# Expert stage of a two-layer kernel: one half of the expert outputs read back during the last expert's tiles

## What was changed

A token's two outputs are now told apart by expert number: the half of the lower expert is parts[0], that of the higher expert parts[1]. Since tiles are sorted by expert, parts[0] is complete when all tiles of experts 0 to 14 have landed. GpSimd, before it issues scatter k, waits for scatter k - 2 (before: k - 4) and counts it in a semaphore, landed; SyncE waits until that count reaches the last tile of expert 14, and then reads parts[0] in 4 pieces of 1 MB into a tile of its own (firsts). After the last tile it reads parts[1] in 8 pieces as before. VectorE adds the 4 pieces of firsts and then the 8 pieces of parts[1]; ScalarE issues the 8 stores. For each tile VectorE has one more small operation (the larger of the two expert numbers) and a wait for it.

```diff
@@ -2531,6 +2531,7 @@
     N_ALL = N_IN + IC * DIM
     AHEAD, ROWS, YS = 8, 10, 4
     CHUNKS, CT = 8, B * TB // 8
+    FCHUNKS, FT = 4, B * TB // 4
     partr = parts.rearrange("(j l) d -> j l d", j=2)
     outr = out.rearrange("(c t p) d -> c p t d", c=CHUNKS, t=CT)
     with Scope(nc, "exp") as m:
@@ -2541,7 +2542,9 @@
         hT = [m.sb(f"hT{i}", [P, 2, IC, P], F32R) for i in range(2)]
         share = [m.sb(f"share{i}", [P, 2]) for i in range(2)]
         weight = m.sb("weight", [P, TILES])
+        firsts = m.sb("firsts", [P, B * TB, DIM])
         stride = m.sb("stride", [P, 1])
+        later = [m.sb(f"later{i}", [P, 1]) for i in range(2)]
         offset = [m.sb(f"offset{i}", [P, 1]) for i in range(2)]
         target = m.sb("target", [P, TILES], mybir.dt.uint32)
         yout = [m.sb(f"y{i}", [P, DIM]) for i in range(YS)]
@@ -2559,7 +2562,9 @@
         s_stride, s_offset, s_target = m.sem("stride_set"), m.sem("offset_done"), m.sem("target_done")
         s_y, s_yout = m.sem("y_made"), m.sem("y_copied")
         s_put = [m.sem(f"scattered{i}") for i in range(YS)]
-        s_part = [[m.sem(f"part{j}_in{c}") for c in range(CHUNKS)] for j in range(2)]
+        s_part = [m.sem(f"second_in{c}") for c in range(CHUNKS)]
+        s_early = [m.sem(f"first_in{c}") for c in range(FCHUNKS)]
+        s_later, s_landed = m.sem("later_done"), m.sem("landed")
         s_first, s_sum, s_out = m.sem("first_added"), m.sem("summed"), m.sem("stored")
 
         def part(slot, hl, at, n):
@@ -2570,9 +2575,8 @@
             if landed:
                 eng.wait_ge(s_gather[k % AHEAD], 16 * landed)
 
-        def piece(c, j):
-            at = j * CT * DIM
-            held = w[:, c // 2, c % 2, at:at + CT * DIM]
+        def piece(c):
+            held = w[:, c // 2, c % 2, 0:CT * DIM]
             return held.bitcast(F32).rearrange("p (t d) -> p t d", t=CT)
 
         def scattered(eng, k):
@@ -2598,16 +2602,17 @@
                     wait_apart(sp, s_y, end, s_pace)
                     load(e)
                     loaded(e)
+                end = sp.value_load(plan.ends[0:1, EXPERTS - 2:EXPERTS - 1], min_val=1, max_val=TILES)
+                wait_apart(sp, s_landed, end, s_pace)
+                for c in range(FCHUNKS):
+                    lines = partr[0][c * FT * P:(c + 1) * FT * P, :]
+                    sp.dma_start(firsts[:, c * FT:(c + 1) * FT, :],
+                                 lines.rearrange("(t p) d -> p t d", p=P)).then_inc(s_early[c], 16)
                 sp.wait_ge(s_y, TILES)
-                for k in range(TILES - YS, TILES):
-                    scattered(sp, k)
+                sp.wait_ge(s_landed, TILES)
                 for c in range(CHUNKS):
-                    for j in range(2):
-                        lines = partr[j][c * CT * P:(c + 1) * CT * P, :]
-                        sp.dma_start(piece(c, j), lines.rearrange("(t p) d -> p t d", p=P)).then_inc(s_part[j][c], 16)
-                for c in range(CHUNKS):
-                    sp.wait_ge(s_sum, c + 1)
-                    sp.dma_start(outr[c], xs[:, c * CT:(c + 1) * CT, :]).then_inc(s_out, 16)
+                    lines = partr[1][c * CT * P:(c + 1) * CT * P, :]
+                    sp.dma_start(piece(c), lines.rearrange("(t p) d -> p t d", p=P)).then_inc(s_part[c], 16)
                 sp.wait_ge(s_out, 16 * CHUNKS)
 
             @block.gpsimd
@@ -2623,11 +2628,15 @@
                                             bass.IndirectOffsetOnAxis(plan.source[:, k:k + 1], 0)
                                             ).then_inc(s_gather[k % AHEAD], 16)
 
+                def landed(k):
+                    scattered(pool, k)
+                    pool.sem_inc(s_landed, 1)
+
                 def scatter(k):
                     pool.wait_ge(s_yout, k + 1)
                     pool.wait_ge(s_target, k + 1)
-                    if k >= YS:
-                        scattered(pool, k - YS)
+                    if k >= 2:
+                        landed(k - 2)
                     pool.indirect_dma_start(parts, bass.IndirectOffsetOnAxis(target[:, k:k + 1], 0),
                                             yout[k % YS][:, :], None).then_inc(s_put[k % YS], 16)
 
@@ -2637,6 +2646,8 @@
                     if k + AHEAD < TILES:
                         gather(k + AHEAD)
                     scatter(k)
+                landed(TILES - 2)
+                landed(TILES - 1)
 
             @block.scalar
             def _(act):
@@ -2676,6 +2687,9 @@
                         silu(k)
                     if k >= 1:
                         y_out(k - 1)
+                for c in range(CHUNKS):
+                    act.wait_ge(s_sum, c + 1)
+                    act.dma_start(outr[c], xs[:, c * CT:(c + 1) * CT, :]).then_inc(s_out, 16)
 
             @block.vector
             def _(dve):
@@ -2701,7 +2715,11 @@
                                       ALU.add).then_inc(s_weight, 1)
 
                 def choice(k):
-                    dve.scalar_tensor_tensor(offset[k % 2][:, :], rows[k % ROWS][:, DIM + 3:DIM + 4], plan.expertf[:, k:k + 1],
+                    tags = rows[k % ROWS]
+                    dve.tensor_tensor(later[k % 2][:, :], tags[:, DIM + 2:DIM + 3], tags[:, DIM + 3:DIM + 4],
+                                      ALU.max).then_inc(s_later, 1)
+                    dve.wait_ge(s_later, k + 1)
+                    dve.scalar_tensor_tensor(offset[k % 2][:, :], later[k % 2][:, :], plan.expertf[:, k:k + 1],
                                              stride[:, :], ALU.is_equal, ALU.mult).then_inc(s_offset, 1)
 
                 def aim(k):
@@ -2728,13 +2746,15 @@
                         weigh(k)
                         aim(k)
                         inner(k)
+                for c in range(FCHUNKS):
+                    row = xs[:, c * FT:(c + 1) * FT, :]
+                    dve.wait_ge(s_early[c], 16)
+                    dve.tensor_tensor(row, firsts[:, c * FT:(c + 1) * FT, :], row, ALU.add).then_inc(s_first, 1)
                 for c in range(CHUNKS):
                     row = xs[:, c * CT:(c + 1) * CT, :]
-                    dve.wait_ge(s_part[0][c], 16)
-                    dve.tensor_tensor(row, piece(c, 0), row, ALU.add).then_inc(s_first, 1)
-                    dve.wait_ge(s_part[1][c], 16)
-                    dve.wait_ge(s_first, c + 1)
-                    dve.tensor_tensor(row, piece(c, 1), row, ALU.add).then_inc(s_sum, 1)
+                    dve.wait_ge(s_part[c], 16)
+                    dve.wait_ge(s_first, c // 2 + 1)
+                    dve.tensor_tensor(row, piece(c), row, ALU.add).then_inc(s_sum, 1)
 
             @block.tensor
             def _(pe):
```

## The computation

```python
probs = jax.nn.softmax(xt @ Wr.T + bias, axis=-1)
topk_val, topk_idx = jax.lax.top_k(probs, 2)
w = topk_val / (jnp.sum(topk_val, axis=-1, keepdims=True) + EPS)
g = jnp.einsum('th,ehi->tei', xt, Wg)
u = jnp.einsum('th,ehi->tei', xt, Wu)
y = jnp.einsum('tei,eih->teh', jax.nn.silu(g) * u, Wd)
oh = jax.nn.one_hot(topk_idx, E, dtype=x.dtype)
routed = jnp.einsum('tke,tk,teh->th', oh, w, y)
shared = jax.nn.silu(xt @ sWg) * (xt @ sWu) @ sWd
return (routed + shared).reshape(b, s, h)
```

## Baseline

| | us |
|---|---|
| median of 3 runs | 2540.94 |
| the profiled execution, its own time | 2534.64 |
| its span | 2532.9 |
| PE busy in the span | 2267.2 (90%) |
| DVE busy | 1773.7 (70%) |
| ACT busy | 1291.8 (51%) |
| POOL busy | 1352.0 (53%) |

### Profiler output for the unedited kernel

How to read it: one execution, slowest core, us unless ns; L and a number is a source line. 1 busy time by engine, 2 the same in 40 slices (tenths; PEclk the granted TensorE clock), 3 DMA queues, 4 the chain that set the end, 5 groups by cost and what they waited for, 6 DMA issues and landing times. The chain is left out here.

```text
span 2532.9 us, 31998 instructions
## 1 busy us (share of the span) xinstructions
PE 2267.2 (90%) x10784; PEld 1750.5 (69%) x10784; DVE 1773.7 (70%) x3415; ACT 1291.8 (51%) x2254; POOL 1352.0 (53%) x1099
## 2 busy tenths in 40 slices
PE   3699999999999999999685699899899886999993
PEld 2588888888888888888552466566566554777772
DVE  6467676767767676767586698898898896633334
ACT  2255555555555554555466575776766653123331
POOL 0244444444444444444285698997997993243330
PEclk7799999999999999999887799999999998899997
DMA  7555555555554555443436756566465532369846
GB/s 286 210 187 184 186 194 185 190 196 184 181 198 178 193 181 198 176 179 141 166 122 210 239 186 201 185 185 196 160 209 185 187 108 87 117 245 341 339 140 224
DMA packets 148848, 485.09 MB, mean 192 GB/s; under 512 B 24720, under 2 KB 62096, under 8 KB 124880
## 3 DMA queue, kind: packets, MB, share of 16 engines
q1 hardware_dynamic: 141168, 458.30, 51.8%
q0 software_dynamic: 7520, 24.74, 2.8%
HBM read 365.52 MB, written 117.47 MB: 191 GB/s over the span
## 5 line engine op out<-in xcount | busy, mean ns | idle before, releaser
L674 POOL TENSOR_SCALAR att_probs<-att_probs,att_recip 128x512 f32<-128x512 f32 x256 | 179.0, 702 | 370.5 <-DVE att_recip L751 370.5
L1852 POOL TENSOR_TENSOR mix_drive<-mix_du,mix_rows 128x512 f32<-128x512 f32 x256 | 326.6, 1282 | 49.4 <-DMA mix_rows<-bc_d 14.3
L1924 DVE TENSOR_TENSOR_SCAN mix_state<-mix_state,mix_drive 128x512 f32<-128x512 f32 x256 | 312.9, 1222 | 30.7 <-POOL mix_drive L1852 17.8
L593 ACT ACTIVATE att_probs<-att_s,att_bias,att_rq 128x512 f32<-128x512 f32 x256 | 199.9, 781 | 228.3 <-DVE att_bias L747 228.2
L1704 ACT ACTIVATE mix_state<-mix_delta,mix_a 128x512 f32<-128x512 f32 x256 | 175.8, 690 | 228.7 <-DVE mix_drive L1935 187.0
L1837 POOL TENSOR_TENSOR mix_y<-mix_y,mix_drive 128x512 f32<-128x512 f32 x180 | 230.7, 1282 | 45.5 <-DVE mix_drive L1935 45.2
L1613 PE MATMUL mix_down<-mix_wd,mix_hT 128*128 128x512 f32 x512 | 234.0, 600 | 7.4 <-DVE residual_x L1955 7.4
L599 ACT CAST att_pT<-att_pt 128x512 fp32r<-128x512 f32 x256 | 143.6, 590 | 169.6 <-PE att_pt L450 169.5
L746 DVE TENSOR_REDUCE att_nmax<-att_s 128x1 f32<-128x512 f32 x256 | 174.7, 683 | 63.8 <-PE att_s L101 63.6
L787 DVE TENSOR_TENSOR att_pT<-att_pt,att_pT 128x512 fp32r<-128x512 f32 x256 | 170.0, 685 | 62.3 <-ACT att_pT L599 55.4
L99 PE MATMUL att_w<-att_w_qkv,att_cx 128*128 128x256 f32 x512 | 155.8, 304 | 27.7 <-DVE att_w_qkv L733 27.7
(11 more groups left out here) (378 smaller groups left out, 6659.1 us busy)
## 6 DMA issues: line engine op xcount, KB each, us to landing
att_xn<-normT SPq DMA_DIRECT2D x32, 2048.0 KB
mix_gu<-guT SPq DMA_DIRECT2D x64, 1024.0 KB
split_w<-att_expert_w SPq DMA_DIRECT2D x32, 1536.0 KB, 6.4
lead_w<-split_w SPq DMA_DIRECT2D x16, 3072.0 KB, 11.4
att_cx<-ctxT SPq DMA_DIRECT2D x32, 1024.0 KB
mix_rows<-bc_d SPq DMA_DIRECT2D x128, 256.0 KB, 5.0
guT<-att_ffnT SPq DMA_DIRECT2D x32, 512.0 KB, 6.1
mix_wd<-wdT SPq DMA_DIRECT2D x16, 1024.0 KB
```

Source lines behind the costliest of these rows:

```text
L593: act.activation(probs[:, n, :], ps_s[n % 2][:, :], ACT.Exp, bias=bias[:, n:n + 1], scale=rq[:, n:n + 1], accum_out=sums[:, n:n + 1]).then ...
L674: pool.tensor_scalar(probs[:, n, :], probs[:, n, :], recip[:, n:n + 1], 1.0, ALU.mult, ALU.mult).then_inc(s_pn, 1)
L1852: pool.tensor_tensor(drive[q % RING][:, :], du[i % DUS][:, :], rows[g % ROWS][:, 0, :], ALU.mult).then_inc(s_drive, 1)
L1924: dve.tensor_tensor_scan(h[:, :], h[:, :], drive[q % RING][:, :], 0.0, ALU.mult, ALU.add).then_inc(s_scan, 1)
```

## Timing with the edit

New time over old: 0.9965, so close to no change.

The kernel after takes 2530.34 us (median of 6 runs, 2524.05 to 2532.51) against 2539.64 us before (6 runs, 2533.48 to 2541.59): ratio 0.9965, 95% interval 0.9950 to 0.9981, so between about 5 and 13 us faster, 9.3 by the medians.

The account below looks back on a forecast made before the run. The prediction took the kernel behind the last tile to be bound by DMA. From 2540.9 us it took 10.7 us for the half read early, all else at nothing: about 2530 us, range 2526 to 2536.

Parts of the forecast that it names:

- Bytes set the end: Behind the last tile: DMA bounds the stretch, so 4.19 MB less at 391 GB/s takes 10.7 us out.
- The early read is free: Last expert's tiles: DMA is used at 0.14 there, so 4 MB fit in some 12 us.
- VectorE, free after the last tile, adds the half that was read early at no cost: After the last tile: VectorE adds the early half in about 10 us, to about 2501, when the first late piece lands.
- VectorE has its last sum about 15 us after the first late read: At the end: eight more additions of about 1.36 us end near 2512, and the last store can follow by 2516.
- ScalarE's stores: At the end: stores no longer wait for SyncE's issues, but behind full DMA engines this adds nothing.
- Two scatters in flight allow 10 us for a landing: Expert tiles: a scatter lands 2.8 us after issue when DMA is quiet; two deep allows about 10 us.
- its way to a slower kernel: While expert weights are read: one scatter every 6 us over some 35 tiles costs about 32 us, about 2562; slower: 0.07.
- The added small operation of VectorE fits under its idle time: Each tile: the extra operation costs 0.2 to 0.3 us, under an idle time of 1.25 us, so nothing.

## Afterwards

### Why the prediction was right, and which steps missed

The measured time, 2530.34 us, is the predicted 2530 (2540.94 less 10.7), and the main cause of it is the one forecast. That it agrees to half a us is luck: the kernel before, timed again beside the kernel after, took 2539.64 us, 1.3 us less than the start of the sum, and the gain was 9.3 us, 1.4 less than forecast. The change reads one of the two halves of the expert outputs, 4.19 MB, while the last expert's tiles run, and takes it out of the stretch behind the last tile, which is bound by DMA. With the first half read late again and all else of the change kept, the kernel took 2539.50 us, ratio 1.0001 to before, and the stretch from the first read-back behind the last tile (the first late read) to the end went from 25.2 us back to 35.7. The ratio of the change itself was 0.9965 (0.9950 to 0.9981).

- Bytes set the end: 4.19 MB at 391 GB/s is 10.7 us. Right: that stretch went from 36.1 to 25.2 us, 10.9 us less, where about 25.5 us were forecast for it.
- The early read is free. Right: in 20 us of the last tiles DMA went from 54 to 265 GB/s, and TensorE stayed busy 19.83 of 20 us (before 19.84).
- VectorE, free after the last tile, adds the half that was read early at no cost. Missed by 0.96 us, a term put at nothing. The additions run while GpSimd issues the last two scatters, and these took 2.94 and 1.90 us in place of 0.97. With the additions held until all scatters had landed, both took 0.97 us, and the first late read came 0.96 us sooner after the last output copy.
- Left out of the sum: GpSimd now counts each landed scatter between its wait and its next issue. With the additions held, 0.82 us pass from the end of the last output copy to the scatter's start, where it was 0.27. On the last scatter this 0.55 us is on the path. It is not a wait for a landing: with four scatters allowed, where the one waited for was issued 20 us earlier, 0.81 us pass in the last tiles as well. No run took the count alone away, so that the count is the cause is argued from the place of the gap. These two make the stretch from the last output copy to the first late read 4.6 us in place of 3.1, and 10.9 - 1.5 is the 9.4 us gained at the end.
- VectorE has its last sum about 15 us after the first late read, ready for the last store. Missed: 18.8 us (the last addition ends at 2524.31, the first read is issued at 2505.49). ScalarE's stores, in their own queue, went out while reads were still under way, and the last pieces came in later. It cost nothing, for bytes set the end: with the stores issued by SyncE behind the reads, the last addition came 4 us sooner and the end took 25.0 us, the same. That part of the change was rightly priced at nothing.
- Two scatters in flight allow 10 us for a landing, and a scatter lands after 2.8 us. This was the weakest step. It used a landing from a quiet stretch. While weights were read the landing took 11.0 us in the median, longer than two tiles, and the scatters fell 12 us behind those of a kernel with four allowed. The prediction named this as its way to a slower kernel (2562 us), and the throttling did happen. Its rate was right: it took about 12 us for a landing, and there was a scatter every 6.06 us. Its price was wrong: it reckoned with 35 tiles and 32 us, but the lag grew over some 20 tiles, and it left out that the four buffers for ScalarE's outputs absorb a lag of some two tiles and that most of the lag is made up when the weights are in. In the profile of the changed kernel ScalarE waited 16.2 us in all for landings and TensorE 2.9 us, and behind the longest of TensorE's waits its granted clock fell to 0.50 for about 2 us; in the profiles of two other kernels that allow two scatters nothing of this reached TensorE. With four scatters allowed again the kernel took 2531.18 us: no difference that these runs resolve.
- The added small operation of VectorE fits under its idle time. Right: the idle time behind it went from 1.25 to 1.05 us in most tiles.

### What to carry to other kernels

Where the end of a kernel is bound by bytes, look for bytes that can move earlier, into a stretch where DMA stands idle, and price them by the rate at the end: 4.19 MB were worth 10.9 us here, while another issuing engine for the stores was worth nothing. The stretch ahead of the end pays some of it back: 1.5 us here, in the gap and in the longer scatters. A wait on landed DMAs is to be priced by the landing time of the busiest stretch it spans (11.0 us), not of the quiet one (2.8 us), and by the buffers that can hold the lag. Work moved into a gap still shares something with whatever runs there: here an addition on VectorE that ran beside the last scatter put 1 us on the path.

### What the runs showed of the hardware

An addition on VectorE with both inputs and the output in SBUF holds up GpSimd's issue of an indirect DMA. In the changed kernel the first two of the four additions of 128x2048 ran from 2498.28 to 2500.56 and from 2500.48 to 2502.77:

```profile
2498.28 2.28 DVE L2752 TENSOR_TENSOR residual_x<-exp_firsts,residual_x 128x2048 f32<-128x2048 f32 x1
```

```profile
2500.48 2.29 DVE L2752 TENSOR_TENSOR residual_x<-exp_firsts,residual_x 128x2048 f32<-128x2048 f32 x1
```

The scatter started at 2498.47 ended at 2501.41, and the one started at 2501.72 ended at 2503.62: each 0.85 us after the end of the addition it met. Alone such an instruction takes 0.97 us. In two other kernels that add the early half at this place (stores by SyncE, and four scatters allowed) the two scatters took 2.94 and 1.89 to 1.90 us as well; with the additions held, both took 0.97. VectorE was not slowed: the four additions took 8.89 us, and 8.90 us with GpSimd idle. The Trainium skill, "SBUF — State Buffer", section "SBUF: two separate sides", says that the two engines share a port pair as an exclusive lock, and that VectorE takes it for an operation with two SBUF inputs, against a GpSimd operation that reads SBUF. A scatter's row numbers (exp_target) lie in SBUF, so by that rule it would wait, and the trace agrees on the waiting, to the end of the addition. That the reading of these row numbers is what waits is not shown. The trace does not show the lock held against VectorE in return, whose next addition began before GpSimd's instruction had ended.

With two scatters allowed in flight they landed later in the median than with four, while the same weights were read: 11.0 us in the median against 6.6 (each over six to nine scatters of one stretch of 40 us, 2290 to 2330; the three other profiles with two allowed have 10.6, 11.0 and 10.0 us there). From 2330 to 2370 it is 11.0 against 5.0 us. With two they left in pairs, with four one by one every 5 us. Limiting the depth did not shorten the landing; it lengthened it. That the pairs are what lengthened it is argued, not shown.
